# A transformer block with attention and routed experts: second norm folded into the expert weights and the gate, shorter slot rows, and another order of SyncE and of the tail

**Profiler page.** How to read it: one execution, slowest core, us unless ns; L and a number is a source line. 1 busy time by engine, 2 the same in 40 slices (tenths; PEclk the granted TensorE clock), 3 DMA queues, 4 the chain that set the end, 5 groups by cost and what they waited for, 6 DMA issues and landing times.

```text
span 1541.7 us, 22392 instructions
## 1 busy us (share of the span) xinstructions
PE 1500.8 (97%) x7650; PEld 879.3 (57%) x7650; DVE 972.9 (63%) x1228; ACT 799.5 (52%) x1573; POOL 1201.5 (78%) x667
## 2 busy tenths in 40 slices
PE   7799999999999999999999999999999999999996
PEld 4355555655555555555555555555555555654786
DVE  6466766666666656666666666667666666765632
ACT  3466555555555454555545555555556555544321
POOL 3689877888777777898777777798878989979325
PEclk8899999999999999999999999999999999998999
DMA  3444435433444433433344433433334434320530
GB/s 104 99 98 95 101 104 127 101 102 82 97 100 95 103 92 91 95 75 79 83 100 100 105 93 85 97 82 84 76 91 100 128 82 117 81 62 22 168 106 38
DMA packets 126033, 144.15 MB, mean 94 GB/s; under 512 B 44331, under 2 KB 69424, under 8 KB 125921
## 3 DMA queue, kind: packets, MB, share of 16 engines
q1 hardware_dynamic: 119008, 132.36, 35.4%
q0 software_dynamic: 2560, 6.14, 1.1%
q10 hardware_dynamic: 4352, 4.23, 0.9%
HBM read 18.91 MB, written 12.65 MB: 20 GB/s over the span
## 4 chain that ended last, share of the span: by engine, by line
PE 92%; DVE 4%; SPq 1%; ACT 1%; issue 1%; DMA 1%; POOL 0%; POOLq 0%; DVEq 0%; ACTq 0%
PE ps_w L1295 28%; PE ps_w L1279 17%; PE ps_w L1280 15%; PE ps_m L1237 10%; PE ps_m L1328 4%; PE ps_m L1219 4%; PE ps_w L1313 2%; PE ps_m L1210 2%; PE ps_m L1211 2%; PE ps_m L1212 2%; DVE mxw L977 1%; PE ps_w L1192 1%; PE ps_w L1570 1%; DVE z L991 1%; PE ps_m L1570 1%
## 5 line engine op out<-in xcount | busy, mean ns | idle before, releaser
L575 POOL TENSOR_TENSOR acc<-acc,ring 128x1024 f32<-128x1024 f32 x382 | 918.8, 2405 | 61.6 <-ACT ring L744 13.8
L977 DVE TENSOR_REDUCE mxw<-ps_m 128x1 f32<-128x1024 f32 x508 | 598.1, 1219 | 363.2 <-PE ps_m L1237 360.9
L744 ACT ACTIVATE ring<-ps_w 128x512 f32<-128x512 f32 x1024 | 544.8, 597 | 246.9 <-PE ps_w L1280 241.1
L1295 PE MATMUL ps_w<-ring,V 128*64 128x512 f32 x2048 | 471.1, 602 | 0.0
L1279 PE MATMUL ps_w<-queriesA,keysA 128*128 128x512 f32 x1024 | 432.2, 422 | 1.3 <-ACT ring L744 0.7
L1280 PE MATMUL ps_w<-queriesB,keysB 65*128 65x512 f32 x1024 | 406.9, 397 | 0.0
L575 POOL TENSOR_TENSOR acc<-ring 128x1024 f32<-128x1024 f32 x64 | 151.9, 2374 | 182.8 <-PE ps_w L1313 170.2
L1295 PEld LDWEIGHTS ps_w<-ring,V 128*64 128x64 f32 x2048 | 136.5, 137 | 268.9 <-issue 228.0
L1279 PEld LDWEIGHTS ps_w<-queriesA,keysA 128*128 128x128 f32 x1024 | 194.5, 190 | 88.7 <-issue 45.3
L1280 PEld LDWEIGHTS ps_w<-queriesB,keysB 65*128 65x128 f32 x1024 | 194.9, 190 | 34.2 <-issue 0.7
L1237 PE MATMUL ps_m<-keysA,queriesA 64*128 64x512 f32 x1016 | 187.7, 447 | 10.9 <-DVE qk_rest L965 8.3
(11 more groups left out here) (170 smaller groups left out, 986.0 us busy)
## 6 DMA issues: line engine op xcount, KB each, us to landing
queriesA<-qk_high SPq DMA_DIRECT2D x248, 128.0 KB
keysB<-qk_high SPq DMA_DIRECT2D x124, 128.0 KB
keysA<-qk_rest SPq DMA_DIRECT2D x124, 128.0 KB, 2.3
queriesB<-qk_rest SPq DMA_DIRECT2D x124, 128.0 KB, 2.3
by_sums<-sums SPq DMA_DIRECT2D x240, 64.0 KB, 2.0
keysA<-qk_high SPq DMA_DIRECT2D x93, 128.0 KB
tokens_by_slot<-blank ACTq DMA_DIRECT2D x16, 258.0 KB, 3.6
ring<-tokens_by_slot SPq DMA_DIRECT2D x8, 516.0 KB, 7.2
```

Of the source, the lines that this page charges most:

```text
L575: pool.tensor_tensor(acc[h][:, :], before, P_both(kt), ALU.add).then_inc(summed, 1)
L744: act.activation(P_tile(kt, p), ps_s[k % 3][:, :], ACT.Exp, scale=SCALE).then_inc(exp_done, 1)
L977: dve.tensor_reduce(mxw[h][:, p * HT + qt:p * HT + qt + 1], ps_v[banks][p], AX_X, ALU.max).then_inc(maxed, 1)
L1295: mm = pe.matmul(ps_z[p * DK:(p + 1) * DK, :], V[par][:, kt * P + p * DK:kt * P + (p + 1) * DK], P_tile(kt, p), start=(kt == 0), stop=(kt ...
```

**Starting point.**

| what | value |
|---|---|
| time, median of 3 | 1541.45 us (1540.38 to 1542.08) |
| time of the profiled execution | 1543.46 us |
| its span | 1541.7 us |
| TensorE busy (products) | 1500.8 us, 97% |
| VectorE, ScalarE, GpSimd busy | 972.9, 799.5, 1201.5 us |
| granted TensorE clock, 0 to 50 us | 0.81 |
| 50 to 1380 us | 1.00 |
| 1445 to 1460 us | 0.77 |
| 1460 to 1480 us, 1480 to 1542 us | 1.00, 0.95 |

**Computes.**

```python
def _layernorm(x, axis=-1, eps=1e-05):
    m = jnp.mean(x, axis=axis, keepdims=True)
    v = jnp.var(x, axis=axis, keepdims=True)
    return (x - m) / jnp.sqrt(v + eps)
...
    def _L0_attn_ref(x, w_q, w_k, w_v, w_o):
        ...
        weights = jax.nn.softmax(scores, axis=-1)
        z = jnp.einsum('bhqm,bhmk->bhqk', weights, v)
        ...
        return x + z

    def _L0_ffn_ref(x, Wr, W1, W2):
        ...
        probs = jax.nn.softmax(xf.astype(jnp.float32) @ Wr, axis=-1)
        eidx = jnp.argmax(probs, axis=-1)
        p_tok = jnp.take_along_axis(probs, eidx[:, None], axis=1)[:, 0]
        ...
        keep = rank < cap
        ...
        xe = xf[dispatch]
        h = jnp.maximum(jnp.einsum('ecd,edf->ecf', xe, W1), 0.0)
        ye = jnp.einsum('ecf,efd->ecd', h, W2)
        pe = p_tok[dispatch]
        ye = ye * (pe * valid.astype(ye.dtype))[:, :, None]
        y = jnp.zeros((t, d), dtype=x.dtype).at[dispatch.reshape(-1)].add(ye.reshape(E * cap, d).astype(x.dtype))
        return y.reshape(b, s, d)
    x = x + _L0_attn_ref(_layernorm(x, axis=-1), ...)
    x = x + _L0_ffn_ref(_layernorm(x, axis=-1), ...)
    return x
```

**Modification.**

- Slot rows hold 130 numbers: the token `x` after attention, its gate and its row number. They are scattered straight out of `x2`, which now has 130 numbers for each tile.
- The second norm is not applied to the tokens. Its centring is a product of `centre` (the identity less 1/D everywhere) with `Wr` and with each expert's `W1`; its scale multiplies the shifted logits and, as the relu commutes with a positive factor, the gate.
- SyncE copies uses 0 and 1 of pair 1 before the last placement of pair 0, and loads batch 3's tokens after pair 1's copies.
- At the end, 64 and 20 idle products around the wait for the last scatter become 4 and 14, and the eight products that centre `W1` stand ahead of them.
- Each expert's `W2` products follow its own `W1` products, two banks alternate by tile, and each tile is finished and handed to GpSimd as it ends.

```diff
-    W = 2 * D + 2
+    W = D + 2
-        x2 = sb("x2", [P, TT * D])
+        x2 = sb("x2", [P, TT * W])[:, :].rearrange("p (t w) -> p t w", w=W)
...
+        centre_bank = [ps_s[0], ps_s[1], ps_s[2], ps_z]
-        def down_bank(e, st):
-            if e == E - 1:
-                return [lent_out, lent_max, ps_s[2], lent_turn][st][:, 0:P]
-            return [ps_z, lent_out][e % 2][:, st * P:(st + 1) * P]
+        def down_bank(st):
+            return [ps_z, lent_out][st % 2][:, 0:P]
... SyncE
-                    else:
-                        sp.wait_ge(first_low, 4)
-                        sp.dma_start(queriesB[0][1][0:DK, c].bitcast(F32),
-                                     first_rest_q[own[1], c].bitcast(F32)).then_inc(first_placed[g], 16)
+            def place_first_rest():
+                c = slice(HALF, S)
+                sp.wait_ge(first_low, 4)
+                sp.dma_start(queriesB[0][1][0:DK, c].bitcast(F32),
+                             first_rest_q[DK:P, c].bitcast(F32)).then_inc(first_placed[1], 16)
...
             def pair(j, par, b):
+                if known(j, 0):
+                    for use in range(2):
+                        place(1, nxt, use)
+                    place_first_rest()
+                    sp.dma_start(wr[:, :], w_r).then_inc(wr_loaded, 16)
...
-                    for use in range(4):
+                    for use in range(2 if known(j, 0) else 0, 4):
                         place(j + 1, nxt, use)
+                if known(j, 0):
+                    load_tokens(3)
...
             place_first()
-            load_tokens(3)
-            sp.dma_start(wr[:, :], w_r).then_inc(wr_loaded, 16)
... GpSimd
             def scatter(u, tiles):
...
-                pool.wait_ge(sum_copied, 2 * b + (t0 + nt) // HT)
-                pool.wait_ge(h2_ready, 2 * b + (t0 + nt) // HT)
...
-                        out=slots_d, in_=rows[b % 2][:, t, :], in_offset=None,
+                        out=slots_d, in_=x2[:, i, :], in_offset=None,
... ScalarE: copy_sums, second_norm and end_norm are gone
-            split_high_w1(range(E // 2))
             end_copy(1, 0)
             end_copy(1, 1)
-            copy_sums(B - 1, 1)
             shares(B)
-            end_norm(1)
-            split_high_w1(range(E // 2, E))
+            for e in range(E):
+                act.wait_ge(w1_centred, e + 1)
+                act.activation(w1_high[:, e * F:(e + 1) * F], centre_bank[e % 4], ACT.Copy).then_inc(w1_split, 1)
... VectorE
+                then(dve.reciprocal(total, total))
                 dve.wait_ge(ranks_read, u + 1)
-                dve.reciprocal(rows[b % 2][:, t0:t0 + nt, 2 * D], total).then_inc(index_ready, 1)
+                dve.tensor_tensor(x2[:, part_of(u), D], total, roots[:, B + b, 1, t0:t0 + nt],
+                                  ALU.mult).then_inc(index_ready, 1)
...
             end_half(1)
+            choose(B, lent_out)
             end_root(1)
-            choose(B, lent_out)
             end_root_done(1)
-            end_shift(B)
+            shift(B)
...
-                    if c == 0 and 2 <= e < E - 1:
-                        finish(e - 2)
-                    if c == 0 and e == E - 1:
-                        finish(E - 2)
+                finish(e, [0])
                 if e + 1 < E:
                     low_tokens(e + 1)
-                if e == E - 2:
-                    finish(E - 3)
-            finish(E - 1)
+                finish(e, range(1, ST))
... TensorE
             def end_turn(h, k):
-                pe.wait_ge(end_centred, h * HT + 2 * k + 2)
+                pe.wait_ge(end_added, h * HT + 2 * k + 2)
...
             count_ranks(B, lent_out)
-            spin(64)
+            pe.wait_ge(w1_loaded, 16)
+            for e in range(E):
+                if e >= 4:
+                    pe.wait_ge(w1_ready, e - 3)
+                pe.matmul(centre_bank[e % 4], centre[:, :], w1_sb[:, e * F:(e + 1) * F],
+                          start=True, stop=True).then_inc(w1_centred, 1)
+            spin(4, lent_max)
             pe.wait_ge(scattered[B - 1], 16 * QT)
-            spin(20)
+            spin(14, lent_max)
...
             def down(e):
-                if e >= 2:
-                    pe.wait_ge(ye_ready, ST * (e - 1))
-                for i in range(2):
-                    pe.wait_ge(relu_done[i], FC // 2 * (e + 1))
                 for st in range(ST):
+                    n = e * ST + st
+                    if n >= 2:
+                        pe.wait_ge(ye_ready, n - 1)
                     for c in range(FC):
+                        if st == 0:
+                            pe.wait_ge(relu_done[c % 2], FC // 2 * e + c // 2 + 1)
...
+            turn_tokens(0)
             pe.wait_ge(w1_ready, E)
             pe.wait_ge(w2_loaded, 16 * FC)
-            turn_tokens(0)
             for e in range(E):
-                if e + 1 < E:
-                    turn_tokens(e + 1)
...
-                if 1 <= e < E - 1:
-                    down(e - 1)
-                if e == E - 2:
-                    down(E - 2)
-            down(E - 1)
+                if e + 1 < E:
+                    turn_tokens(e + 1)
+                down(e)
```

More of the change, by code:

```diff
@@ L71, in block_kernel @@
         roots = sb("roots", [P, 2 * B, 3, QT])
-        rows = [sb(f"rows{i}", [P, QT, W]) for i in range(2)]
+        h_rows = [sb(f"h_rows{i}", [P, QT, D]) for i in range(2)]
         blank = sb("blank", [P, W])
         wr = sb("wr", [P, E])
+        wr_c = sb("wr_centred", [P, E])
+        centre = sb("centre", [P, P])
         ex = sb("shifted_logits", [P, TT * E])[:, :].rearrange("p (t e) -> p t e", e=E)
@@ L209, in block_kernel @@
         w2_loaded = sem("w2_loaded")
-        h2_ready = sem("h2_ready")
-        sum_copied = sem("sum_copied")
+        centre_ready = sem("centre_ready")
+        wr_made = sem("wr_made")
+        wr_ready = sem("wr_ready")
+        w1_centred = sem("w1_centred")
         h2_turned = sem("h2_turned")
@@ L236, in h_tok, with x_tiles, x_tile @@
         def h_tok(b):
-            return rows[0][:, :, (b % 2) * D:(b % 2 + 1) * D]
+            return h_rows[b % 2][:, :, :]
+        def x_tiles(b, t0=0, nt=QT):
+            return x2[:, b * QT + t0:b * QT + t0 + nt, 0:D]
+        def x_tile(b, t):
+            return x2[:, b * QT + t, 0:D]
         def turn_bank(b, g):
@@ L336, in _ @@
             for g in range(2):
-                sp.dma_start(x2[:, g * HALF:(g + 1) * HALF].rearrange("p (n d) -> p n d", d=D),
+                sp.dma_start(x_tiles(0, g * HT, HT),
                              x_t[0][:, g * HT:(g + 1) * HT, :]).then_inc(x_loaded[0] if g else x_first, 16)
             def load_tokens(b):
-                sp.dma_start(x2[:, b * S:(b + 1) * S].rearrange("p (n d) -> p n d", d=D),
-                             x_t[b]).then_inc(x_loaded[b], 16)
+                sp.dma_start(x_tiles(b), x_t[b]).then_inc(x_loaded[b], 16)
             def load_weights(j, par):
@@ L454, in store_residual @@
                     sp.wait_ge(end_added, QT)
-                sp.dma_start(out_t[b], x2[:, b * S:(b + 1) * S].rearrange("p (n d) -> p n d", d=D)
-                             ).then_inc(residual_stored, 16)
+                sp.dma_start(out_t[b], x_tiles(b)).then_inc(residual_stored, 16)
             place_first()
-            load_tokens(3)
-            sp.dma_start(wr[:, :], w_r).then_inc(wr_loaded, 16)
             in_order(sp, pair)
@@ L521, in residual @@
                 pool.wait_ge(h_ready, 2 * b + 2)
-                at = x2[:, b * S:(b + 1) * S].rearrange("p (t d) -> p t d", d=D)
-                pool.tensor_tensor(at, at, h_tok(b), ALU.add).then_inc(residual_ready, 1)
+                pool.tensor_tensor(x_tiles(b), x_tiles(b), h_tok(b), ALU.add).then_inc(residual_ready, 1)
             for g in range(2):
@@ L532, in _, with number_rows @@
             residual(0)
[L534 to L539, removed]
+            def number_rows():
+                pool.iota(x2[:, :, W - 1].bitcast(I32), pattern=[[P, TT]], base=0,
                           channel_multiplier=1).then_inc(row_numbers, 1)
@@ L543, in scatter @@
                 b, t0, nt = ROUTED[u]
-                pool.wait_ge(row_numbers, b + 1)
+                pool.wait_ge(row_numbers, 1)
+                pool.wait_ge(slots_cleared, 16 * (E * CAP // CLEARED))
                 pool.wait_ge(index_ready, u + 1)
-                pool.wait_ge(sum_copied, 2 * b + (t0 + nt) // HT)
-                pool.wait_ge(h2_ready, 2 * b + (t0 + nt) // HT)
                 for t in tiles:
@@ L589, in pair @@
                             inverse_root(B + routed(j, "b"))
[L590 to L593, removed]
+                        if known(j, HP) and (h, kt) == (0, 1):
+                            number_rows()
                         if routed(j, "d") is not None and h == 1 and kt % 2 == 1:
@@ L628, in copy_h2T @@
                 act.activation(h2T[:, g * HALF:(g + 1) * HALF], lent_turn, ACT.Copy).then_inc(h2T_ready, 1)
```

(127 more changed lines are left out.)

7 lines of the change are left out of this document (removed).

**Estimate beforehand.** The prediction took the kernel to be bound by TensorE nearly throughout (97% busy), with gains only in the first 60 us and last 100. Terms: -6.5 - 6.5 - 2.3 - 0.5 = -15.8 us, so about 1526 us, range 1518 to 1533.

**Outcome.** The edit saved 1.2% of the run time.

The changed kernel takes 1523.36 us (median of 4, 1521.37 to 1525.03) against 1541.76 us: 18.4 us less, ratio 0.9881, 95% interval 0.9864 to 0.9899. The forecast was 1526 us, in the range 1518 to 1533. The profiled execution took 1523.37 us, its span is 1521.6 us, and the granted clock over it 0.992 (0.986 before). The profiled execution of the kernel before (1543.46 us) was slower than all four timed ones (1540.38 to 1542.32), so differences between the two profiles come out 1.7 us larger than the difference in time. TensorE's busy time went from 1500.8 to 1489.1 us and ScalarE's from 799.5 to 784.1; VectorE (973.9) and GpSimd (1199.7) are as before.

A forecast was written before the change was run, and what follows sets the result against it.

The forecast's parts named there:

- SyncE's queue at the head: First 60 us: copies of uses 0 and 1 of pair 1 going first shorten TensorE's 8.3 us wait; -6.5 us.
- Idle products before the experts: Tail: 14 idle products after the last scatter instead of 84 in all, first expert earlier; -6.5 us.
- Routing of the last tokens: Tail: folding the norm removes centring and scaling, but rank and share steps follow later on VectorE; 0.
- Outputs and experts: End: GpSimd's queue is empty when the last expert comes, -2.3 us; the experts' products stay, about -0.5 us.
- Pairs: In the pairs: ScalarE loses work that TensorE doesn't wait for; 0.
- The way to the other side: Experts: fewer idle products halve TensorE's clock for most of 58 us, over 25 us more, about 1551 us; slower 0.02.

**Why the prediction was right.**

The main cause of the 18.4 us is that TensorE no longer waits behind a late copy in SyncE's queue and no longer runs most of its 84 idle products; it is not the folded norm. With SyncE's order changed alone in the kernel before the ratio was 0.9953; with fewer idle products alone (40 and 14 for 64 and 20) 0.9970; with both 0.9910 (0.9894 to 0.9927). That is 13.9 us, of 17.4 to 18.3 us (0.9887 and 0.9881 in two measurements) for the whole change.

The terms were less exact than their sum. The forecast was -15.8 us; the head and the stage before the experts gave more than their terms, the outputs less, and these errors cancel in part. That much of the closeness is luck.

- **SyncE's queue at the head, forecast -6.5 us: right in kind, too small.** With that order changed alone the kernel took 7.2 us less (0.47% of 1539.95 us), and in the traces pair 3's weight load goes out at 71.58 us instead of 80.21. The prediction took TensorE's wait of 8.3 us, less 1.3 us for ScalarE's and VectorE's split of an operand, and rounded down. The split costs TensorE nothing, for it runs under score products that are already in line: TensorE then waits 0.17 us. And the products of the values behind the wait (16 records) took 5.40 us before, at a granted clock of 0.55 from 40 to 50 us, and 3.65 us after, at 1.00: another 1.7 us. The Trainium skill, "TensorE: Matmul & The Clock Gate", Part 1, has a clock that is halved after idle time and comes back with work; the trace agrees. The lines of the kernel before:

```profile
46.59 1.22 PE L1237 MATMUL ps_m<-keysA,queriesA 64*128 64x512 f32 x4 [8.28 <-DVE qk_rest L965]
47.74 5.40 PE L1295 MATMUL ps_w<-ring,V 128*64 128x512 f32 x16
```

- **Idle products before the experts, forecast -6.5 us: about right.** In the kernel before they ran on behind the count of the ranks as a fixed number, whether or not the slot rows were there, so their worth is read from the second half's sums and not from the slot load. From these sums to the first expert product it took 31.58 us before and 23.42 after, 8.2 less. Fewer idle products alone took 5.9 us off it (31.58 to 25.71), and 6.1 us in the kernel that already had SyncE's new order (30.51 to 24.43). In the time, fewer idle products alone gave 4.6 us by the ratio (0.30%, interval 0.17 to 0.42%), and 6.8 us between the medians of the kernels with SyncE's new order (1532.73 and 1525.94); the timed executions of one kernel differ by 2 to 5 us. The centring products that stand in their place took 8.8 us and not about 7, but they end before the last scatter has landed and hold nothing up.
- **Routing of the last tokens, forecast 0: right up to the last scatter, not behind it.** From the second half's sums to the end of the last scatter's issue it took 16.8 us in seven of the eight traces, with and without folding (17.2 in the kernel before). From there to the first slot load, which waits for the scatter to land, it took 1.3 us in the three traces with rows of 130 numbers, and 1.6, 1.8, 3.0, 3.1 and 3.2 us in the five with rows of 258 (1.6 in the kernel before). Another 0.5 us is in the turn of the first tokens (5.82 us from the slot load to the first product with long rows, 5.29 with short ones). The prediction named the shorter rows and gave them no price. No run had the short rows without the folding, so that it is the rows that bring both gains is likely and not shown.
- **Outputs and experts, forecast -2.3 and -0.5 us: too large.** From the first product to the last output issue 62.39 us became 60.48, -1.9. The products were priced rightly (first product to last tile ready: 58.93 to 58.47 us). The mis-sized term is GpSimd's queue of outputs. The part left over from the expert before is gone, as forecast, but the last expert's own four tiles come every 0.9 us and GpSimd issues one every 1.27 us, so it still issues the last one 2.0 us after the tile is ready (3.5 before): -1.5, not -2.3.
- **Pairs, forecast 0: not quite right, and of both signs.** From pair 3's weight load to the start of the last pair the five kernels without folding take 1306.7 to 1307.6 us and the three runs with it 1307.8 to 1309.2. So the runs with folding are about 1.5 us longer there (means 1308.7 and 1307.2); why was not tried. In the last pair, from its start to the second half's sums, 53.8 us became 51.8. But this stretch took 49.4 to 53.8 us over eight executions, and 49.8 to 53.8 in kernels whose instructions are the same up to there but for the head. The 2.0 us are put down to that spread and not to the change: the profiled execution of before, and no other, has a wait of 3.05 us there, shown below.
- **The way to the other side, a clock at half for most of the experts: it did not come.** The granted clock is 1.00 from 1454 to 1513 us, which is nearly all of the experts. With no idle products at all (not the 14 behind the wait, nor the 4 before it) TensorE was idle for 4.66 us; the clock was then 0.66 over the ten us around the first products (their starts are 0.43 us apart, not 0.23), and the way from the first product to the last output 62.0 us, not 60.4. So even none costs 1.6 us there by the trace, and not 25. The Trainium skill, same page and part, would have the clock fall in such a gap; the trace agrees.

What stays open is the worth of the folding and the short rows in the time: 0.9899 without them, 0.9881 and 0.9887 with them, all within each other's intervals. By the traces the kernels with short rows gain 0.5 us at the turn of tokens and 0.3 to 1.9 us in the landing of the last scatter, and the same kernels, which also have the folding, lose about 1.5 us in the pairs.

**What to carry to other kernels.**

Where an in-order queue stands in front of a wait that needs late data, look at what lies behind it that is ready already: here the copies of the next pair, behind one late copy and two loads, held TensorE for 8.3 us in a kernel in which it is 97% busy. Count idle products against the event that ends the idle time, not by a fixed number: put them behind the wait, enough to bridge from there to the data and no more (14 for 3.4 us here). If work is folded away that no engine on the chain waits for, price it at nothing. If several small edits come together, time first those that leave the arithmetic alone: one queue's order and the number of idle products were three quarters of this gain.

**What the runs showed of the hardware.**

VectorE's product of z with the reciprocal sums (128x512, both inputs in SBUF) takes 0.68 us alone. In the kernel before, 27 of 60 took more than 0.74 us, up to 3.65. All but one of the 27 started while one of GpSimd's additions ran, and ended 0.55 or 0.56 us after that addition did; one of them (1401.88 + 1.67 = 1403.55, the addition ends at 1402.99):

```profile
1400.63 2.36 POOL L575 TENSOR_TENSOR acc<-ring 128x1024 f32<-128x1024 f32 x1
1401.88 1.67 DVE L991 TENSOR_TENSOR z<-by_sums,z 128x512 f32<-128x512 f32 x1
```

In the eight traces together it is 208 of 210. "SBUF — State Buffer" of the Trainium skill, section "SBUF: two separate sides", says that of two such instructions the one that starts first gets the port pair that VectorE and GpSimd share for its whole length, and the other is blocked; the traces agree, and VectorE's operation ends 0.55 us behind.

The longest case is one of the two exceptions. It started 0.70 us before GpSimd's addition, while a scatter was being issued, and still ended 0.56 us after the addition did (1386.90 + 2.39 = 1389.29):

```profile
1385.89 0.99 POOL L550 DMA_INDIRECT tokens_by_slot<-rows,scatter_at  x1 [0.15 <-POOL acc L575]
1386.20 3.65 DVE L991 TENSOR_TENSOR z<-by_sums,z 128x512 f32<-128x512 f32 x1
...
1386.90 2.39 POOL L575 TENSOR_TENSOR acc<-acc,ring 128x1024 f32<-128x1024 f32 x1
```

TensorE then waited 3.05 us for VectorE's maxima, and its granted clock from 1393 to 1400 us was 0.50:

```profile
1393.79 2.08 PE L1328 MATMUL ps_m<-wo,z 128*128 128x128 f32 x8 [3.05 <-DVE mxw L977]
...
1395.90 0.69 DVE L997 TENSOR_TENSOR x<-ps_m,x 128x512 f32<-128x512 f32 x1 [2.17 <-PE ps_m L1328]
```

```profile
1393.00:1400.00 7.00, 6.21 (x20) 4.32 (x22) 1.81 (x3) 1.79 (x3) 5.90 (x6) 0.50 0.17 63
```

In the other seven executions the same operation at the same place took 0.68 us, beside the same two instructions of GpSimd, and the clock stayed at 1.00. What stretched it here no run shows. It makes the last pair of this execution the longest of the eight; the other seven still differ by 3.1 us.
